# A decoder layer with routed experts on one core: tokens stored split into fp16 halves, and tiles loaded by a transposing transfer

## The chip, the cores and the metric

The kernel runs on one core of one Trainium2 chip. The metric is the device time of one execution in microseconds, lower is better. A kernel's number is the median over several executions.

## The reference, cut to what matters

Sixteen batch rows of 128 tokens with 256 features each pass through attention, a gated long convolution, and a mixture of experts. Everything is float32.

```python
x = x + _L0_attn_ref(_layernorm(x), Wq, bq, Wk, bk, Wv, bv, Wo, bo)        # 16 heads of 16
x = x + _L0_xattn_ref(_layernorm(x), k, fside_S2_0, ctx_2048, ctx_2048, 8)  # FFT convolution
x = x + _L0_ffn_ref(_layernorm(x), ...)

# _L0_ffn_ref, with 16 experts, 4 per token, inner size 176, shared inner size 704
topk_w, topk_idx = top_k(softmax(x @ gate_w.T), 4)
combine = (one_hot(topk_idx, 16) * (topk_w / topk_w.sum(-1, keepdims=True))[..., None]).sum(1)
shared = silu_mul(x @ shared_gate_up.T) @ shared_down.T * sigmoid(x @ shared_gate_vec.T)
sparse = sum over experts e of silu_mul(x @ expert_gate_up[e].T) @ expert_down[e].T * combine[:, e]
return shared + sparse
```

## The kernel before

The kernel has two stages.

**The row stage.** A batch row (128 tokens) is one tile of 128 partitions. Each engine runs a loop over steps; in a step it walks through a list of short pieces written out by hand in the table ORDER. An entry such as "nm3:5" means: in step s do the piece nm3 for row s - 5. So up to eight rows are in work at once, and an engine's queue is strictly the order of its list. Semaphores (class Signal) tie the engines: `sig.wait(eng, r)` makes the engine wait until the piece behind the signal has been done for row r. float32 operands of matmuls are split into two fp16 parts, high and low, and three products are taken. The pieces that matter here:

- On PE: cv0 to cv3 are the convolution's products for the four quads of groups (L585, L589), t5 transposes the third normalised row for routing and the shared expert (L613), pt0 to pt3 transpose probabilities (L540), at0 to at3 apply them (L552), Th0 and Th1 transpose the shared expert's inner values (L665).
- On ACT: kh0 to kh3 round the products of v and context to fp16 (kv_hi, L896), ex0 to ex3 are the exponentials (L865), nm3 is the third normalisation (L803, into x_norm of ring 2), hh0 copies inner values (L936), ph0 to ph3 copy transposed probabilities (L877).
- On POOL: kv0 to kv3 are the products of v and context (L1452), kl0 to kl3 their low parts (kv_lo, L1464), rt1 to rt3 roots for the normalisations (L1424), sk1, sk2 and sko the skip path (L1472, L1476, L1482), pg counts filled tiles (L1496), sct0 to sct3 send the normalised row to its slots.

A token has four experts, so it has four slots in the table x_slots in device memory. Slots of one expert are filled in tiles of 128. sct0 to sct3 are indirect transfers issued by POOL (L1503), each with one row of 256 float32 per token (1 KB). x_slots is cleared ahead of them by SP. The third normalised row has two buffers, and nm3 waits for the scatters of two rows back.

**The tile stage.** When all rows are done, 79 tiles are worked off. SP loads tile t from x_slots into one of eight buffers (load_tile, L451). PE transposes it into PSUM (turn_x, L747), ACT copies it out as fp16 (x_hi, L979), DVE subtracts that to get the low part (x_lo, L1373). Then come six products with the expert's gate and up weights (gate_up, L758); the expert's number is a value that PE's sequencer loads from the table of tiles (L793). ACT takes the tanh (L985), DVE forms the inner values (L1378, L1384, L1386), PE transposes them (turn_inner, L770), ACT and DVE split them (L991, L1392), PE takes the five down products (down_tile, L781 to L785), and ACT copies the result out (L998) and stores it. POOL gathers four rows per token from the stored results (L1534), DVE weighs and adds them (L1402), and SP stores the output row. On PE step s holds turn_x(s), gate_up(s - 1), the load of expert s, turn_inner(s - 2) and down_tile(s - 3).

The buffers of the tile stage lie on memory of the row stage, so the profile names them by their old names: toeplitz_hi, kv_hi and kv_lo are the loaded tiles, toeplitz_hi also the split parts, stage and kv the results, toeplitz_lo and conv_gated the gathered rows.

## Time and profile before

| | us |
|---|---|
| median of 3 executions | 634.67 |
| lowest and highest | 628.40, 638.75 |
| the profiled execution | 628.95 |
| its span, first to last instruction | 627.1 |
| busy in the span: PE, DVE, ACT, POOL | 567.6, 491.4, 415.7, 396.7 |
| mean granted clock of TensorE | 0.98 of full |

All rows further down come from that one profiled execution, and count microseconds from the start of its span. What lies between span and execution time is 1.9 us. A "busy" PE is the union of the modelled times of its matmuls; PEld is the load of weights beside them. L12 is line 12 of the kernel before.

### The profile page before, as it was taken

How to read it: one execution, taken by the hardware profiler on the slowest of the kernel's cores; microseconds unless marked ns; L12 is line 12 of the kernel's file. 1: busy time of each engine (PE TensorE's matmuls, PEld its weight loads, DVE VectorE, ACT ScalarE, POOL GpSimd, SP SyncE). 2: the span in 40 equal slices, each digit the busy share in tenths (PEclk: the TensorE clock that was granted, in tenths of full speed). 3: DMA queues.
4: the chain of work that ended last, by engine and by line, in shares of the span. 5: the costliest groups of instructions: out<-in, count | busy, mean ns of one | idle time of the engine just before them, and what ended most of it. 6: DMA issues, size and time to landing. Idle time of an engine off the chain costs nothing.

```text
span 627.1 us, 18412 instructions
## 1 busy us (share of the span) xinstructions
PE 567.6 (91%) x5801; PEld 452.2 (72%) x5801; DVE 491.4 (78%) x1516; ACT 415.7 (66%) x1060; POOL 396.7 (63%) x439
## 2 busy tenths in 40 slices
PE   0578899999999999999999999978799999999980
PEld 0257688898897898888888988965477777767750
DVE  3557788989989789899879778677577799999892
ACT  3578877778768778787687685533266666666650
POOL 1118668889888888877788878696100255465563
PEclk9989999999999999999999999999799999999996
DMA  5934343233243232342312011012445577788753
GB/s 155 305 118 119 97 148 110 84 120 106 101 135 100 89 119 85 119 136 77 104 52 94 19 68 53 18 37 92 135 136 134 164 215 220 220 240 231 207 172 97
DMA packets 55679, 78.92 MB, mean 126 GB/s; under 512 B 7330, under 2 KB 46370, under 8 KB 55588
## 3 DMA queue, kind: packets, MB, share of 16 engines
q1 hardware_dynamic: 37300, 48.51, 25.2%
q0 software_dynamic: 6912, 18.88, 10.5%
q10 hardware_dynamic: 11376, 10.36, 4.8%
q8 instruction: 51, 0.84, 0.5%
q14 instruction: 40, 0.33, 0.2%
HBM read 44.43 MB, written 33.29 MB: 124 GB/s over the span
## 4 chain that ended last, share of the span: by engine, by line
PE 80%; POOL 6%; issue 5%; DVE 2%; DMA 2%; ACT 2%; SPq 1%; POOLq 0%; DVEq 0%; ACTq 0%
PE ps L758 12%; PE ps L655 9%; PE ps L552 7%; PE ps L585 6%; PE ps L486 6%; PE ps L677 5%; PE ps L770 4%; PE ps L781 4%; PE ps L540 4%; PE ps L605 4%; PE ps L589 3%; PE ps L747 3%; POOL kv_lo L1464 2%; PE ps L513 2%; PE ps L523 2%
## 5 line engine op out<-in xcount | busy, mean ns | idle before, releaser
L1464 POOL TENSOR_TENSOR kv_lo<-kv,kv_hi 128x512 f16<-128x512 f32 x64 | 80.4, 1256 | 31.4 <-ACT kv_hi L896 31.2
L1534 POOL DMA_INDIRECT toeplitz_lo<-y_slots,slots x44 | 42.7, 971 | 87.4 <-DMA y_slots<-stage 62.6
L758 PE MATMUL ps<-w_gate_up_hi,toeplitz_hi 128*128 x316 | 85.1, 317 | 0.0
L1503 POOL DMA_INDIRECT x_slots<-x_norm,slots x64 | 69.1, 1080 | 18.9 <-issue 14.7
L1452 POOL TENSOR_TENSOR kv<-ctx_t_sb,v_t 128x512 f32<-128x512 f32 x64 | 69.1, 1088 | 15.9 <-ACT v_t L885 15.8
L865 ACT ACTIVATE probs<-ps,row_neg_max 128x128 f32<-128x128 f32 x256 | 71.6, 392 | 1.1 <-DVE row_neg_max L1070 0.9
L552 PEld LDWEIGHTS ps<-v_ones,probs_t 128*128 128x128 f32 x512 | 62.2, 192 | 2.2
L552 PE MATMUL ps<-v_ones,probs_t 128*128 128x17 f32 x512 | 60.7, 256 | 0.0
L585 PE MATMUL ps<-kv_hi,toeplitz_hi 128*128 128x128 f16 x256 | 56.3, 220 | 3.3 <-POOL kv_lo L1464 1.8
L979 ACT ACTIVATE toeplitz_hi<-ps 128x256 f16<-128x256 f32 x79 | 30.3, 383 | 42.1 <-ACT stage L998 17.9
L1424 POOL TENSOR_TENSOR ln_rstd<-ln_var,minus_half 128x1 f32<-128x1 f32 x48 | 30.4, 634 | 41.0 <-DVE ln_var L1025 39.9
L585 PE MATMUL ps<-kv_hi,toeplitz_lo 128*128 128x128 f16 x256 | 56.0, 219 | 0.0
L585 PE MATMUL ps<-kv_lo,toeplitz_hi 128*128 128x128 f16 x256 | 56.0, 219 | 0.0
L1107 DVE TENSOR_TENSOR conv_gated<-ps,ctx_t_sb 128x512 f32<-128x512 f32 x64 | 43.7, 684 | 13.8 <-PE ps L589 13.6
L1373 DVE TENSOR_TENSOR toeplitz_hi<-ps,toeplitz_hi 128x256 f16<-128x256 f32 x79 | 33.5, 424 | 24.2 <-ACT toeplitz_hi L979 20.9
L758 PE MATMUL ps<-w_gate_up_lo,toeplitz_hi 128*128 x158 | 50.1, 317 | 0.0
L1070 DVE TENSOR_REDUCE row_neg_max<-ps 128x4 f32<-128x512 f32 x64 | 43.3, 681 | 8.1 <-PE ps L529 8.1
L589 PE MATMUL ps<-kv_hi,toeplitz_lo 128*128 128x64 f16 x256 | 49.4, 193 | 0.0
L589 PE MATMUL ps<-kv_lo,toeplitz_hi 128*128 128x64 f16 x256 | 49.4, 193 | 0.0
L589 PE MATMUL ps<-kv_hi,toeplitz_hi 128*128 128x64 f16 x256 | 49.3, 193 | 0.0
L896 ACT ACTIVATE kv_hi<-kv 128x512 f16<-128x512 f32 x64 | 40.1, 626 | 9.9 <-PE ps L589 7.2
L877 ACT ACTIVATE probs_t<-ps 128x512 f32<-128x512 f32 x64 | 38.9, 612 | 11.2 <-PE ps L540 11.0
(224 smaller groups left out, 2050.2 us busy)
## 6 DMA issues: line engine op xcount, KB each, us to landing
stage<-in_w_units SPq DMA_DIRECT2D x36, 512.0 KB, 3.7
x_slots<-zeros SPq DMA_DIRECT2D x15, 512.0 KB
toeplitz_hi<-x_slots SPq DMA_DIRECT2D x40, 128.0 KB, 3.0
y_slots<-stage ACTq DMA_DIRECT2D x40, 128.0 KB, 3.3
y_slots<-kv ACTq DMA_DIRECT2D x39, 128.0 KB, 3.1
kv_hi<-x_slots SPq DMA_DIRECT2D x20, 128.0 KB
x_slots<-zeros SPq DMA_DIRECT2D x1, 2432.0 KB
kv_lo<-x_slots SPq DMA_DIRECT2D x19, 128.0 KB, 3.3
```

Source lines behind the costliest of these rows:

```text
L552: last = nc.tensor.matmul(bank("av")[:, h * (HD + 1):(h + 1) * (HD + 1)], pT[g % 2][:, s, :], v_sb[row % 2][:, h, :], start=True, stop=Tru ...
L585: nc.tensor.matmul(to, toep_w[a][:, QUADS * g + h, 0, :], kvh[b][g % 2][:, h, :, :].rearrange("p c n -> p (c n)"), start=first, stop=end, ...
L589: last = nc.tensor.matmul(to[:, 64:128], toep_w[a][:, QUADS * g + h, 1, :], kvh[b][g % 2][:, h, 0, :], start=first, stop=end, skip_group_c ...
L655: last = nc.tensor.matmul(bank(use)[:, 0:CH], xT[a][row % 2][:, kc, :], sgu[b][:, c, kc, side, :], start=first, stop=end)
L758: last = nc.tensor.matmul(psum[2 + t % 2][:, 0:2 * INTER], bxT[a][t % 2][:, kc, :], egu[b][:, bass.ds(e, 1), kc, :].rearrange("p a n -> p ...
L865: last = nc.scalar.activation(sm[g % 2][:, s, :], bank(f"sc{g}")[:, s * P:(s + 1) * P], ACT.Exp, bias=mx[row % 2][:, g, s:s + 1])
L1070: nc.vector.tensor_reduce(mx[row % 2][:, g, :], bank(f"sc{g}")[:].rearrange("p (s n) -> p s n", n=P), X, ALU.max, negate=True).then_inc(ma ...
L1107: nc.vector.tensor_tensor(to, y, cT.broadcast_to([P, QUADS, KC, SIDE, SIDE]), ALU.mult)\
L1452: nc.gpsimd.tensor_tensor(kv[g % 2][:], cs.broadcast_to([P, SIDE, SIDE, SIDE]), vs.broadcast_to([P, SIDE, SIDE, SIDE]), ALU.mult).then_inc ...
L1464: nc.gpsimd.tensor_tensor(flat(kvh[1][g % 2]), kv[g % 2][:].rearrange("p h j i -> p (h j i)"), flat(kvh[0][g % 2]), ALU.subtract).then_inc ...
L1503: pool.indirect_dma_start(out=xbuf, out_offset=bass.IndirectOffsetOnAxis(ap=slots[:, row, j:j + 1], axis=0), in_=xn[2][row % 2][:], in_off ...
L1534: pool.indirect_dma_start(out=yg[n][j], out_offset=None, in_=ybuf[0:(last_tile(row) + 1) * P], in_offset=bass.IndirectOffsetOnAxis(ap=slot ...
```

## The change

Tokens are split before they are sent. ACT copies the normalised row to fp16 (piece xs1, function split_x) right behind nm3, POOL subtracts that copy from it (piece xs2, rest_of_x), and the scatter sends both parts, 512 fp16 per token, which is 1 KB as before. In the tile stage SP's load is a transfer with transpose, which puts the four 128x128 squares of a tile (high and low, two halves of the features) with features on partitions, as the product wants them. turn_x, x_hi and x_lo are gone, and gate_up waits for the load itself. Each engine's tile loop is a step shorter, and the expert's number is loaded a step ahead. The third normalised row now has one buffer: nm3 of row r waits until xs2 and t5 of row r - 1 are done.

```diff
     "ACT":
-"kh2:4 ex2:3 nm3:5 hh0:6 ph1:3 ex3:3 xh:5 ..."
+"kh2:4 ex2:3 nm3:5 xs1:5 hh0:6 ph1:3 ex3:3 xh:5 ..."
     "POOL":
-"kv1:3 kl0:3 rt3:4 kv2:3 kl1:3 kl2:3 kv3:3 rt1:0 sk1:3 pg:5 sk2:3 kl3:3 rs:1 sko:3 sct0:5 sct1:5 "
+"kv1:3 kl0:3 rt3:4 kv2:3 kl1:3 kl2:3 kv3:3 rt1:0 sk1:3 pg:5 sk2:3 xs2:5 kl3:3 rs:1 sko:3 sct0:5 sct1:5 "
...
-        xbuf = nc.dram_tensor("x_slots", (SLOTS, E), F32, kind="Internal").ap()
+        xbuf = nc.dram_tensor("x_slots", (SLOTS, 2 * E), F16, kind="Internal").ap()
...
-        xn = [ring("x_norm0_", 1, [P, E]), ring("x_norm1_", 1, [P, E]), ring("x_norm2_", 2, [P, E])]
+        xn = [ring("x_norm0_", 1, [P, E]), ring("x_norm1_", 1, [P, E]), ring("x_norm2_", 1, [P, E])]
+        xs = ring("x_split", 2, [P, 2, E], F16)
...
             def load_tile(t):
-                t_xT.wait(sp, t - NX)
-                sp.dma_start(xg[t % NX], xbuf[t * P:(t + 1) * P, :]).then_inc(s_xg[t % NX], 16)
+                t_gu.wait(sp, t - NX)
+                sp.dma_start(xg[t % NX].rearrange("p h c n -> p (h c) n"), xbuf[t * P:(t + 1) * P, :], transpose=True)\
+                    .then_inc(s_xg[t % NX], 16)
...
-            def turn_x(t):
-                if t < 2:
-                    emptied(0 + t)
-                pe.wait_ge(s_xg[t % NX], 16 * (t // NX + 1))
-                t_xlo.wait(pe, t - 2)
-                for c in range(KC):
-                    last = nc.tensor.transpose(psum[t % 2][:, c * P:(c + 1) * P], xg[t % NX][:, c * P:(c + 1) * P], id_sb[:])
-                last.then_inc(t_xT.sem, 1)
-
             def gate_up(t):
                 if t < 2:
                     emptied(2 + t)
-                t_xlo.wait(pe, t)
+                pe.wait_ge(s_xg[t % NX], 16 * (t // NX + 1))
                 t_inner.wait(pe, t - 2)
...
-            for s in range(TILES + 3):
-                for piece, behind in ((turn_x, 0), (gate_up, 1), (turn_inner, 2), (down_tile, 3)):
+            def read_expert(t):
+                experts[t] = pe.value_load(table[0:1, t:t + 1], min_val=0, max_val=EXPERTS - 1)
+
+            read_expert(0)
+            for s in range(TILES + 2):
+                for piece, behind in ((gate_up, 0), (read_expert, -1), (turn_inner, 1), (down_tile, 2)):
...
-            def scattered(row):
+            def split_read(row):
+                xs_lo.wait(act, row - 1)
+                xn3_T.wait(act, row - 1)
+
+            def split_x(row):
+                normed[2].wait(act, row)
                 if row >= 2:
                     act.wait_ge(s_sc[row % 2], 64 * (row // 2))
-                xn3_T.wait(act, row - 2)
+                nc.scalar.activation(xs[row % 2][:, 0], xn[2][0][:], ACT.Copy).then_inc(xs_hi.sem, 1)
...
-            def x_hi(t):
-                t_xT.wait(act, t)
-                t_gu.wait(act, t - 2)
-                nc.scalar.activation(bxT[0][t % 2].rearrange("p c n -> p (c n)"), psum[t % 2][:, 0:E], ACT.Copy)\
-                    .then_inc(t_xhi.sem, 1)
-
...
-            def x_lo(t):
-                t_xhi.wait(dve, t)
-                t_gu.wait(dve, t - 2)
-                nc.vector.tensor_tensor(bxT[1][t % 2].rearrange("p c n -> p (c n)"), psum[t % 2][:, 0:E],
-                                        bxT[0][t % 2].rearrange("p c n -> p (c n)"), ALU.subtract).then_inc(t_xlo.sem, 1)
-
...
+            def rest_of_x(row):
+                xs_hi.wait(pool, row)
+                if row >= 2:
+                    pool.wait_ge(s_sc[row % 2], 64 * (row // 2))
+                nc.gpsimd.tensor_tensor(xs[row % 2][:, 1], xn[2][0][:], xs[row % 2][:, 0], ALU.subtract)\
+                    .then_inc(xs_lo.sem, 1)
+
             def scatter(j):
                 def piece(row):
                     pool.wait_ge(s_clear, 16 * (row + 1))
-                    normed[2].wait(pool, row)
+                    xs_lo.wait(pool, row)
                     slots_done.wait(pool, row)
...
 def combine_at(row):
-    return last_tile(row) + 9
+    return last_tile(row) + 8
```

What the change does to the queues, at three places. First POOL in the row stage, before, from the first low part of a row's products to the low part kl3 (v_t1 marks row 3, waits stand in brackets):

```order
L1464 TENSOR_TENSOR kv_lo0<-kv0,kv_hi0 128x512 [waits conv_ready,kv_hi]
L1452 TENSOR_TENSOR kv1<-ctx_t_sb1,v_t1 128x512 [waits kv_lo,kv_hi]
L1424 TENSOR_TENSOR ln_rstd0_0<-ln_var0_0,minus_half 128x1 [waits ln0_done,ln0_step]
L1472 TENSOR_TENSOR skip_products<-v_t1,ctx_t_sb1 128x256 [waits skip_sum,ctx_loaded1,v_t_ready]
L1496 TENSOR_TENSOR tiles_filled<-tiles_filled,tile_opened 128x16 [waits page_step]
L1476 TENSOR_TENSOR skip_products<-skip_products,skip_sb 128x256 [waits skip_one]
L1464 TENSOR_TENSOR kv_lo1<-kv1,kv_hi1 128x512 [waits conv_ready,kv_hi]
```

The same place in the new kernel:

```order
L1451 TENSOR_TENSOR kv_lo0<-kv0,kv_hi0 128x512 [waits conv_ready,kv_hi]
L1439 TENSOR_TENSOR kv1<-ctx_t_sb1,v_t1 128x512 [waits kv_lo,kv_hi]
L1411 TENSOR_TENSOR ln_rstd0_0<-ln_var0_0,minus_half 128x1 [waits ln0_done,ln0_step]
L1459 TENSOR_TENSOR skip_products<-v_t1,ctx_t_sb1 128x256 [waits skip_sum,ctx_loaded1,v_t_ready]
L1483 TENSOR_TENSOR tiles_filled<-tiles_filled,tile_opened 128x16 [waits page_step]
L1463 TENSOR_TENSOR skip_products<-skip_products,skip_sb 128x256 [waits skip_one]
L1489 TENSOR_TENSOR x_split1<-x_norm2_0,x_split1 128x256 [waits x_split_hi]
L1451 TENSOR_TENSOR kv_lo1<-kv1,kv_hi1 128x512 [waits conv_ready,kv_hi]
```

xs2 of row 1 (x_split1) now stands between sk2 and kl3 of row 3. Second, ACT in the row stage, before, from kh2 of row 2 (kv_hi0) through ex2 and nm3 of row 1 (x_norm2_1) to ex3:

```order
L896 ACTIVATE kv_hi0<-kv0 128x512 [waits conv_ready,kv_ready]
L865 ACTIVATE probs0<-ps7,row_neg_max1 128x128 [waits probs_transposed,maxed]
L865 ACTIVATE probs0<-ps7,row_neg_max1 128x128 x3
L803 ACTIVATE x_norm2_1<-x2_1,ln_shift2_1,ln_rstd2_1 128x256 [waits ln2_step]
L936 ACTIVATE inner_t0_hi<-ps5 128x384 [waits inner_transposed]
L877 ACTIVATE probs_t1<-ps4 128x512 [waits attended,probs_transposed]
L865 ACTIVATE probs1<-ps1,row_neg_max1 128x128 [waits probs_transposed,maxed]
```

The same place in the new kernel:

```order
L895 ACTIVATE kv_hi0<-kv0 128x512 [waits conv_ready,kv_ready]
L864 ACTIVATE probs0<-ps7,row_neg_max1 128x128 [waits probs_transposed,maxed]
L864 ACTIVATE probs0<-ps7,row_neg_max1 128x128 x3
L797 ACTIVATE x_norm2_0<-x2_1,ln_shift2_1,ln_rstd2_1 128x256 [waits xn3_transposed,x_split_lo,ln2_step]
L809 ACTIVATE x_split1<-x_norm2_0 128x256 [waits ln2_done]
L935 ACTIVATE inner_t0_hi<-ps5 128x384 [waits inner_transposed]
L876 ACTIVATE probs_t1<-ps4 128x512 [waits attended,probs_transposed]
```

The normalisation has two more waits, one of them for POOL's x_split_lo, and the copy stands behind it. Third, PE in the tile stage, before, from the last down product over the transposes of the next tile to its first gate and up product:

```order
L783 MATMUL ps<-w_down_rest,toeplitz_hi 128x256
L785 MATMUL ps<-w_down_rest,toeplitz_hi 128x256
L747 MATMUL ps<-identity,kv_lo 128x128 [waits tile_x_lo,tile_loaded6]
L747 MATMUL ps<-identity,kv_lo 128x128
L758 ISA [waits tile_inner,tile_x_lo]
L758 MATMUL ps<-w_gate_up_hi,toeplitz_hi 128x352
```

The same place in the new kernel:

```order
L775 MATMUL ps<-w_down_rest,toeplitz_hi 128x256
L777 MATMUL ps<-w_down_rest,toeplitz_hi 128x256
L750 ISA [waits tile_inner,tile_loaded0]
L750 MATMUL ps<-w_gate_up_hi,toeplitz_hi 128x352
L750 REGISTER_ALU
```

The transposes are gone, and the product waits for the load (tile_loaded) where it waited for the low part (tile_x_lo).

## Rows read from the trace of the kernel before

**Rows 1.** The page's busy us, share of the span and instructions of each engine:

```profile
PE 567.6 (91%) x5801; PEld 452.2 (72%) x5801; DVE 491.4 (78%) x1516; ACT 415.7 (66%) x1060; POOL 396.7 (63%) x439
```

**Rows 2.** Busy time by stretches (instructions), granted clock, DMA share, GB/s:

```profile
core 0: us, PE busy (x) PEld busy (x) DVE busy (x) ACT busy (x) POOL busy (x), PEclk, DMA share, GB/s
97.00:416.00 319.00, 316.61 (x3753) 270.95 (x3751) 268.20 (x814) 234.80 (x580) 263.22 (x285) 1.00 0.27 89
444.00:609.00 165.00, 162.39 (x1178) 113.95 (x1179) 135.60 (x447) 106.36 (x314) 63.92 (x73) 0.98 0.67 191
```

**Rows 3.** Timeline of POOL: start, us, instruction, [idle before <- what ended it]

```profile
271.16 1.15 POOL L1464 TENSOR_TENSOR kv_lo<-kv,kv_hi 128x512 f16<-128x512 f32 x1 [0.97 <-ACT kv_hi L896]
272.27 1.06 POOL L1452 TENSOR_TENSOR kv<-ctx_t_sb,v_t 128x512 f32<-128x512 f32 x1
274.65 0.55 POOL L1424 TENSOR_TENSOR ln_rstd<-ln_var,minus_half 128x1 f32<-128x1 f32 x1 [1.31 <-DVE ln_var L1025]
275.17 0.73 POOL L1472 TENSOR_TENSOR skip_products<-v_t,ctx_t_sb 128x256 f32<-128x256 f32 x1
275.86 0.22 POOL L1496 TENSOR_TENSOR tiles_filled<-tiles_filled,tile_opened 128x16 f16<-128x16 f16 x1
276.03 0.73 POOL L1476 TENSOR_TENSOR skip_products<-skip_products,skip_sb 128x256 f32<-128x256 f32 x1
```

**Rows 4.** Timeline of ACT over the same stretch:

```profile
270.45 0.63 ACT L896 ACTIVATE kv_hi<-kv 128x512 f16<-128x512 f32 x1 [0.48 <-PE ps L589]
...
271.98 0.61 ACT L803 ACTIVATE x_norm<-x,ln_shift,ln_rstd 128x256 f32<-128x256 f32 x1
272.48 0.50 ACT L936 ACTIVATE inner_t_hi<-ps 128x384 f16<-128x384 f32 x1
272.85 0.62 ACT L877 ACTIVATE probs_t<-ps 128x512 f32<-128x512 f32 x1
```

**Rows 5.** Timeline of PE over the same stretch:

```profile
270.16 0.19 PE L589 MATMUL ps<-kv_hi,toeplitz_lo 128*128 128x64 f16 x1
...
273.83 0.42 PE L613 MATMUL ps<-identity,x_norm 128*128 128x128 f32 x2
...
274.85 0.96 PE L552 MATMUL ps<-v_ones,probs_t 128*128 128x17 f32 x8
```

**Rows 6.** Timeline of POOL, the same piece for row 13:

```profile
372.25 0.73 POOL L1476 TENSOR_TENSOR skip_products<-skip_products,skip_sb 128x256 f32<-128x256 f32 x1
```

**Rows 7.** Timeline of PE, the transpose of row 12:

```profile
371.93 0.42 PE L613 MATMUL ps<-identity,x_norm 128*128 128x128 f32 x2
```

**Rows 8.** Timeline of PE, the first transpose of the tile stage:

```profile
444.80 0.66 PE L747 MATMUL ps<-identity,toeplitz_hi 128*128 128x128 f32 x2 [3.04 <-DMA toeplitz_hi<-x_slots]
...
446.69 0.47 PE L758 MATMUL ps<-w_gate_up_hi,toeplitz_hi 128*128 x1
```

**Rows 9.** Busy time in one stretch, columns as in rows 2:

```profile
444.40:451.20 6.80, 5.83 (x21) 3.55 (x22) 1.98 (x7) 1.78 (x5) 0.00 (x0) 0.50 0.65 203
```

**Rows 10.** Timeline of the tile stage, SP's queue and PE:

```profile
500.19 0.32 SPq L451 DMA_DIRECT2D toeplitz_hi<-x_slots  x1
...
501.67 0.27 PE L785 MATMUL ps<-w_down_rest,toeplitz_hi 128*128 x1
...
501.78 0.38 PE L747 MATMUL ps<-identity,kv_hi 128*128 128x128 f32 x2
...
502.00 0.31 PE L758 MATMUL ps<-w_gate_up_hi,toeplitz_hi 128*128 x1
```

**Rows 11.** Line L1373: durations min/median/max in ns, first and last start:

```profile
L1373 DVE TENSOR_TENSOR toeplitz_hi<-ps,toeplitz_hi x79: 415/425/426, 446.0 to 605.3; 128x256 f16<-128x256 f32 x79
```

**Rows 12.** Who waited for what: us in total, times, longest:

```profile
PEld ps L770 <- issue: 21.1, 75, 0.5
```

**Rows 13.** The page's DMA issues: KB each, median us to landing:

```profile
toeplitz_hi<-x_slots SPq DMA_DIRECT2D x40, 128.0 KB, 3.0
```

**Rows 14.** The chain that ended last, in order of time, two pieces:

```profile
446.69 1.94 PE ps L758 x6
451.51 0.89 PE ps L758 x6
```

More of the change, by code:

```diff
@@ L612, in t_norm3 @@
                 for c in range(KC):
-                    last = nc.tensor.transpose(bank("xT")[:, c * P:(c + 1) * P], xn[2][row % 2][:, c * P:(c + 1) * P],
+                    last = nc.tensor.transpose(bank("xT")[:, c * P:(c + 1) * P], xn[2][0][:, c * P:(c + 1) * P],
                                                id_sb[:])
@@ L714, in list_tiles @@
                 for n in range(2):
-                    last = nc.tensor.matmul(to[0:1, 128:128 + TAB], ecol_sb[:, n:n + 1], onehot[n][:], start=n == 0,
+                    last = nc.tensor.matmul(to[0:1, 128:128 + TAB], ecol_sb[:, n:n + 1], onehot[n], start=n == 0,
                                             stop=n == 1)
@@ L1403, in combine @@
                                                op0=ALU.mult, op1=ALU.add).then_inc(combined.sem, 1)
-            for s in range(TILES + 3):
-                for piece, behind in ((x_lo, 0), (gate_tile, 1), (inner_lo_tile, 2)):
+            for s in range(TILES + 2):
+                for piece, behind in ((gate_tile, 0), (inner_lo_tile, 1)):
                     if 0 <= s - behind < TILES:
@@ L1413, in _ @@
                 for j in range(TOP):
[L1414 removed]
+                    if combine_at(row) + j >= TILES + 2:
                         combine(row, j)
@@ L1510, in _ @@
             pool.wait_ge(s_filled, 1)
-            pieces = {"rs": rope_sin, "sk1": skip_one, "sk2": skip_two, "sko": skip_out, "pg": fill_tiles, "c2": weigh_slot}
+            pieces = {"rs": rope_sin, "sk1": skip_one, "sk2": skip_two, "sko": skip_out, "pg": fill_tiles, "c2": weigh_slot, "xs2": rest_of_x}
             for n in range(3):
```

36 lines of the change are left out of this document (16 added, 20 removed), and 4 rows, old and new, of the table ORDER.

## The prediction

> **What bounds the kernel now.** I read the page's busy times first, then the table by stretches, then the timelines of POOL, ACT and PE over one batch row in the middle of the run, and last the tile stage. PE is busy 91% of the span and is ahead of every other engine [rows 1]. By stretches there are two stages that matter: from 97 to 416 us, where the sixteen batch rows pass through attention, convolution, routing and the shared expert, PE is busy 316.61 of 319.00 us, and in the tile stage from 444 to 609 us it is busy 162.39 of 165.00 [rows 2]. So in both stages PE sets the pace, and whatever makes PE wait is paid in full, while work taken from ACT, DVE or POOL pays nothing by itself. The reader should see one more thing in the timelines: engines take their work strictly in the order written, so it matters where in its queue a piece stands, not only how long it is.
>
> **The tile stage: what is removed.** The 79 tiles come one every 2.04 us: the subtraction L1373 that each had starts at 446.0 for the first and 605.3 for the last, 159.3 us over 78 steps [rows 11]. Inside one tile PE starts the last matmul of the down product at 501.67, the two transposes L747 at 501.78 and the first gate and up product at 502.00, so the transposes hold PE 0.22 us [rows 10]. They go, and 79 x 0.22 = 17.4 us go with them. ACT's copy and DVE's subtraction of each tile go too. They lay beside PE's work, and neither engine becomes late by losing work. One thing may come on top: PE now waits 21.1 us in 75 places ahead of L770 with the cause "issue" [rows 12], and what stands ahead of it is the load of the expert's number. With the wait for x_lo gone ahead of the gate and up product, PE's sequencer can run further ahead and hide some of it. Bounds: 0 and 21; I take 3, as the load stays in the same place. At the stage's head PE waits 3.04 us for the first load (444.80), and then goes through transposes, copy and subtraction before the first product at 446.69 [rows 8, 9]. In the new kernel the product follows the landing, 1.9 us earlier, less whatever the transposing transfer takes longer. I take 1.5. Sum of the stage: 17.4 + 3 + 1.5 = 22 us gained, between 17 and 40.
>
> **The tile stage: what is added.** The load is now a transposing transfer of the same 128 KB. No row shows one. A plain one takes 0.32 us of SP's queue [rows 10] and lands after 3.0 us [rows 13]. Load t + 8 is issued when product t is done, seven periods of 1.78 us ahead of its use, so landing later costs nothing up to some 12 us. What counts is how often SP can issue one. The nearest row is 0.32 us, the far bound is one at a time, 3.0 us, and it decides only above the new period, 2.04 - 0.26 = 1.78 us. I take no cost and keep the far bound as a rival. The Trainium skill (DMA: Bandwidth & Descriptors, Latency and other measured facts) gives a DMA transpose an effective 261 GB/s; an estimate from it is 0.50 us for 128 KB, which would leave the sum as it is. The Trainium skill (VectorE: DVE Perf Modes, The three transpose paths) speaks against the change: 1309 ns for one 128x128 square through the crossbar and 390 ns on TensorE. A tile has four such squares, an estimate of 5.2 us a tile if they went one behind the other, 79 x 5.2 = 411 us for the stage. No row here shows either.
>
> **The row stage: two pieces and one wait.** ACT gets a copy to fp16 (xs1) right behind the third normalisation (nm3), and POOL a subtraction (xs2) behind the skip product sk2 of a later row. The copy is 128x256: between half of L896's 0.63 us, 0.32, and 0.63 itself [rows 4]; I take 0.38. The subtraction is between half of L1464's 1.15, 0.58, and L1476's 0.73 for the same elements [rows 3]; I take 0.68. POOL has idle time for that (263 of 319 us busy [rows 2]). But the normalised row now has one buffer instead of two, and so ACT's nm3 of row r waits until POOL's xs2 of row r-1 is through. Where does that stand? POOL does xs2(r-1) behind sk2(r+1), as the order in the section on the change shows.
>
> In the trace, nm3 of row 8 starts at 271.98 [rows 4], and PE transposes its result at 273.83 [rows 5]. POOL's sk2 of row 9, behind which xs2 of row 7 would stand, runs from 276.03 to 276.76 [rows 3]. That is later than PE's need. And POOL can't come earlier. Its pieces ahead of sk2 hang on ACT's kv_hi at 270.45, which hangs on PE's first convolution product, whose last matmul starts at 270.16 and is over at 270.35 [rows 3 to 5]. So the new chain from there is: kv_hi to 271.08; kv_lo from 271.16 to 272.31; kv to 273.33; the root (0.55), 273.85; the skip product (0.73, overlapping a little), 274.55; tiles_filled, 274.7; sk2, 275.45; xs2, 276.1; nm3 (0.08 + 0.61), 276.8; PE's transpose at 276.9 instead of 273.83. Difference 3.1 us. In this row POOL also waited 1.31 us for DVE's ln_var [rows 3]; with that wait kept it is 276.76 + 0.68 + 0.08 + 0.61 + 0.05 = 278.2, difference 4.35. For the transpose of row 12 there is neither that wait nor a root: sk2 of row 13 runs from 372.25 to 372.98 [rows 6], xs2, nm3 and the hand-over give 374.4 against PE's 371.93 [rows 7], difference 2.5. PE has nothing else to do meanwhile, since it takes its work in order, and the chain hangs on PE's own earlier work, so the loss comes again with every row and isn't caught up. What is late next: behind nm3 on ACT stand xs1, inner_t_hi and probs_t, for which PE's L552 at 274.85 waits, 1.02 us behind its transpose [rows 4, 5]. ACT took 273.47 - 271.98 = 1.49 us from nm3's start to that end, and takes 0.28 more with xs1 between (ends overlap by 0.1), 1.77 against 0.61 + 0.05 + 1.02 = 1.68. That, and the exponentials behind it, cost PE some 0.3 us a row.
>
> Places: rows 1 to 14 (row 0 has nobody ahead of it; for row 15 POOL has no row behind it). Three late ones at 2.5 and eleven between 3.1 and 4.35, where I take 3.6, as DVE has more slack in a longer row and its wait will shrink: 7.5 + 39.6 = 47. With 14 x 0.3 = 4 it is 51 us, between 42 and 59.
>
> **The clock.** PE would stand idle 2.5 to 4.4 us in one piece in each row. Here the only long pause of PE beside full work is the one of 3.04 us ahead of 444.80 [rows 8], and the granted clock is 0.50 from 444.4 to 451.2 [rows 9]; six products of L758 take 1.94 us there and 0.89 behind [rows 14]. A low stretch of 6.8 us costs 3.4 us of full-speed work where PE would else be busy, so 14 places cost between 0 and 48 us. The pause here came behind lighter work than a row has. I take a little under half, 22. The Trainium skill (TensorE: Matmul & The Clock Gate, Part 1) has the clock at half after idleness and back at full once the engine is busy; by that rule each of these pauses could cost its low stretch, and the trace agrees at its one pause.
>
> **Sum.** The profiled execution took 628.95 us (span 627.1). 628.95 + 51 + 22 - 22 = 680. The median of the three runs, 634.67, is 5.7 above the profiled execution, and one of them lies below it; I add 2 and say 682.
>
> **The rivals.** (a) The transfer paces the tile stage. For it: a transfer of a new kind, on a queue that has to issue 79 of them. Against it: the plain one takes 0.32 us of the queue and the engines that move bytes are 0.67 busy in this stage [rows 2]. At one landing after the other, 3.0 us a tile, the stage takes 79 x 3.0 = 237 us in place of 161; the gain of 22 falls away, 76 come on top: 628.95 + 51 + 22 + 76 = 778. It decides from 1.78 us a tile.
> (b) The wait between POOL and ACT doesn't bite: nm3 finds xs2 of the row ahead done, since POOL's queue comes to run further ahead than in this trace. Price: none of the 51 and 22, so 628.95 - 22 + 3 for the added pieces = 610, faster. It decides from the point where xs2 ends before PE wants its transpose, 2.5 us earlier than the chain above gives in the cheapest row. For it speaks only that POOL has idle time in each row; against it that this time lies in waits on ACT and DVE [rows 3].
> (c) The wait bites, but the clock holds at full speed: 628.95 + 51 - 22 = 658. For it: PE is at full work in all but the pause.
> (d) The wait bites and each pause takes the full low stretch: 628.95 + 51 + 48 - 22 = 706.
>
> **How the numbers follow.** The wait bites with the transfer hidden: 0.83. Inside it (c) has 0.23, the forecast between them 0.38 and (d) 0.22. (a) has 0.10, (b) 0.07. Low end: 658 less 10 for the low bounds of the stall and of the tile stage, 648. High end: 706 plus 8 for the high bound of the stall, 714. Outside are (a), (b) and small tails. About 2% is what a measurement of this kernel can tell from no change. Faster by more is (b) alone, 0.07; within 2% (up to 641.5) would need the 51 to shrink to under 35 with no clock cost, 0.02 out of the 0.83; the rest, 0.91, is slower.
>
> **What would show it.** In the new profile: ACT's nm3 with idle time ahead of it ended by POOL's x_split, in 14 rows; PE's transpose of x_norm2 with idle time of 2.5 to 4.4 us ended by ACT's x_norm; a batch row of 28 us or more in place of the 24.5 here (371.93 less 273.83, four rows [rows 5, 7]); a granted clock below 1.00 between 97 us and the tile stage; tiles every 1.78 us and no idle time of PE ended by x_slots behind the first. I am wrong if PE still comes to its transposes every 24.5 us (then b), if tiles come every 2 us or more with PE waiting for loads (a), and wrong in the size if the clock does otherwise than I took.

## The result, and the profile after

The changed kernel takes 734.08 us (median of 10 runs, 731.97 to 738.04), the kernel before 633.16 us on the same chips (10 runs): a ratio of 1.1625, with a 95% interval of 1.1585 to 1.1664. The forecast was 682 us, with a range of 648 to 714. The sign and the place are as predicted, the size isn't. The profiled execution took 732.91 us, with a span of 731.0 and a mean granted clock of 0.883.

First the place. In the changed kernel the waits of PE, and in them the row that the prediction asked for, read so (total us, times, longest):

```profile
PE ps L614 <- ACT x_norm L797: 45.4, 14, 4.2
PE ps L750 <- DMA toeplitz_hi<-x_slots: 4.2, 1, 4.2
PE ps L666 <- ACT probs_t L876: 2.7, 5, 0.5
```

POOL over one row, in the stretch that answers to [rows 3]:

```profile
269.91 1.16 POOL L1451 TENSOR_TENSOR kv_lo<-kv,kv_hi 128x512 f16<-128x512 f32 x1 [0.31 <-ACT kv_hi L895]
271.02 1.07 POOL L1439 TENSOR_TENSOR kv<-ctx_t_sb,v_t 128x512 f32<-128x512 f32 x1
273.07 0.55 POOL L1411 TENSOR_TENSOR ln_rstd<-ln_var,minus_half 128x1 f32<-128x1 f32 x1 [0.97 <-DVE ln_var L1018]
...
274.44 0.72 POOL L1463 TENSOR_TENSOR skip_products<-skip_products,skip_sb 128x256 f32<-128x256 f32 x1
275.12 0.67 POOL L1489 TENSOR_TENSOR x_split<-x_norm,x_split 128x256 f16<-128x256 f32 x1
```

and ACT and PE behind it, in answer to [rows 4, 5]:

```profile
275.88 0.60 ACT L797 ACTIVATE x_norm<-x,ln_shift,ln_rstd 128x256 f32<-128x256 f32 x1 [5.01 <-issue]
276.51 0.42 ACT L809 ACTIVATE x_split<-x_norm 128x256 f16<-128x256 f32 x1
```

```profile
272.56 0.19 PE L590 MATMUL ps<-kv_hi,toeplitz_lo 128*128 128x64 f16 x1
276.53 0.62 PE L614 MATMUL ps<-identity,x_norm 128*128 128x128 f32 x2 [3.78 <-ACT x_norm L797]
```

xs2 of the row ahead ends at 275.79, nm3 starts 0.09 us later, and PE comes to its transposes at 276.53 after 3.78 us with nothing to do. The same holds in all 14 rows: nm3 starts 0.08 or 0.09 us behind the end of xs2. ACT's idle time ahead of nm3 is put down to "issue" in 13 of these rows and to POOL's x_split in one only; the starts in time show what it waited for. Reading the name alone would have missed it.

Second, the clock. At or just behind every one of the 14 pauses a stretch at 0.50 begins, that is at 1.2 GHz in place of 2.4. Busy time, granted clock, DMA share and GB/s of the changed kernel in the row stage, in four of these stretches, their sum over all 14, and in the tile stage [rows 2, 9]:

```profile
core 0: us, PE busy (x) PEld busy (x) DVE busy (x) ACT busy (x) POOL busy (x), PEclk, DMA share, GB/s
97.00:416.00 319.00, 282.14 (x2753) 232.02 (x2751) 206.09 (x605) 185.84 (x458) 196.59 (x220) 0.84 0.23 76
...
109.40:116.20 6.80, 6.30 (x26) 4.90 (x27) 2.58 (x6) 5.02 (x13) 0.34 (x1) 0.50 0.32 113
140.10:157.20 17.10, 15.93 (x88) 12.91 (x89) 5.07 (x14) 9.48 (x23) 5.83 (x7) 0.50 0.23 82
...
276.60:283.40 6.80, 6.80 (x27) 5.00 (x28) 2.71 (x7) 4.48 (x12) 0.91 (x1) 0.50 0.18 64
307.40:317.60 10.20, 8.55 (x34) 6.51 (x34) 2.72 (x7) 5.96 (x15) 2.18 (x4) 0.50 0.21 70
...
sum 132.90, PE 123.74 PEld 97.23 DVE 50.56 ACT 73.31 POOL 34.05; mean PE 8.84 PEld 6.94 DVE 3.61 ACT 5.24 POOL 2.43
...
566.00:711.00 145.00, 142.18 (x995) 92.42 (x994) 106.91 (x360) 82.65 (x230) 62.33 (x70) 1.00 0.95 210
```

In the fourteen stretches PE was busy 123.74 us, and at full clock half of that would have done: 62 us lost, an estimate. Nine stretches last 6.8 us, as the one of [rows 9], but two last 10.2 and three 17.1.

Third, the tile stage. The first product starts at 562.01, after 4.25 us of idle time [rows 8], and SP's queue and the waits ahead of L762 read, in answer to [rows 10, 12] (for L451 the duration in ns, min/median/max, first and last start):

```profile
L451 SPq DMA_TRANSPOSE toeplitz_hi<-x_slots x40: 1188/1241/2332, 558.5 to 690.6; - x40
```

```profile
562.01 0.47 PE L750 MATMUL ps<-w_gate_up_hi,toeplitz_hi 128*128 x1 [4.25 <-DMA toeplitz_hi<-x_slots]
```

```profile
PEld ps L762 <- issue: 26.8, 74, 1.0
```

The transposing load holds SP's queue for 1.24 us against 0.32, and it is hidden. But the tiles come every 1.87 us in the median, not every 1.78. (The periods in this text are the differences between the starts of the first product of each tile, in the timeline of PE; before they are 2.01 in the median and 2.04 in the mean.) From the first product to PE's end the stage took 446.7 to 610.4 = 163.7 us before and takes 562.0 to 714.7 = 152.7 us after: 11 us gained.

### The profile page after: what moved, and what is told of

The parts are those of the page before. It is cut to its first block, busy times and chain, and to the rows that moved or that the text cites. A ratio compares the mean times of both kernels' runs of the same rounds, so it can differ in the third digit from the quotient of the medians.

```text
span 731.0 us, 17763 instructions
## 1 busy us (share of the span) xinstructions
PE 620.1 (85%) x5643; PEld 480.0 (66%) x5643; DVE 466.3 (64%) x1437; ACT 401.2 (55%) x997; POOL 398.1 (54%) x455
## 2 busy tenths in 40 slices
DMA packets 87277, 78.90 MB, mean 108 GB/s; under 512 B 49042, under 2 KB 77970, under 8 KB 87188
## 4 chain that ended last, share of the span: by engine, by line
PE 60%; issue 19%; POOL 10%; ACT 5%; DVE 3%; DMA 2%; SPq 1%; POOLq 0%; ACTq 0%; DVEq 0%
PE ps L750 10%; PE ps L553 7%; PE ps L487 6%; PE ps L656 6%; PE ps L762 4%; PE ps L773 4%; PE ps L541 3%; PE ps L678 3%; POOL kv_lo L1451 3%; PE ps L586 2%; PE ps L606 2%; POOL kv L1439 2%; ACT probs L864 2%; POOL x_slots L1497 2%; PE ps L524 1%
## 5 line engine op out<-in xcount | busy, mean ns | idle before, releaser
L553 PEld LDWEIGHTS ps<-v_ones,probs_t 128*128 128x128 f32 x512 | 83.6, 247 | 4.3 <-issue 2.7
L1497 POOL DMA_INDIRECT x_slots<-x_split,slots x64 | 70.3, 1099 | 18.6 <-issue 15.4
L553 PE MATMUL ps<-v_ones,probs_t 128*128 128x17 f32 x512 | 79.4, 296 | 0.0
L797 ACT ACTIVATE x_norm<-x,ln_shift,ln_rstd 128x256 f32<-128x256 f32 x32 | 19.2, 600 | 78.4 <-issue 60.0
L586 PE MATMUL ps<-kv_lo,toeplitz_hi 128*128 128x128 f16 x256 | 57.8, 226 | 0.0
L978 ACT ACTIVATE stage<-ps 128x176 f32<-128x176 f32 x79 | 25.1, 318 | 50.7 <-PE ps L750 47.1
L1070 DVE RECIPROCAL softmax_recip<-ps 128x16 f32<-128x16 f32 x16 | 4.1, 258 | 76.4 <-PE ps L553 76.4
L1365 DVE SCALAR_TENSOR_TENSOR stage<-stage,ps 128x176 f32<-128x176 f32 x79 | 26.7, 338 | 40.6 <-ACT stage L978 40.4
L541 PE MATMUL ps<-identity,probs 128*128 128x128 f32 x256 | 49.7, 329 | 3.3 <-ACT probs L864 3.2
L1254 DVE TENSOR_TENSOR inner_t_lo<-ps,inner_t_hi 128x384 f16<-128x384 f32 x32 | 17.7, 556 | 52.9 <-ACT inner_t_hi L935 52.1
```

Of the source, the lines that this page charges most:

```text
L541: last = nc.tensor.transpose(bank(f"pt{g}")[:, s * P:(s + 1) * P], sm[g % 2][:, s, :], id_sb[:])
L553: last = nc.tensor.matmul(bank("av")[:, h * (HD + 1):(h + 1) * (HD + 1)], pT[g % 2][:, s, :], v_sb[row % 2][:, h, :], start=True, stop=Tru ...
L586: nc.tensor.matmul(to, toep_w[a][:, QUADS * g + h, 0, :], kvh[b][g % 2][:, h, :, :].rearrange("p c n -> p (c n)"), start=first, stop=end, ...
L1497: pool.indirect_dma_start(out=xbuf, out_offset=bass.IndirectOffsetOnAxis(ap=slots[:, row, j:j + 1], axis=0), in_=xs[row % 2][:].rearrange( ...
```

## The experiments

**One number altered: the split a row ahead.**

```diff
-rt1:0 sk1:3 pg:5 sk2:3 xs2:5 kl3:3
+rt1:0 sk1:3 pg:5 sk2:3 xs2:4 kl3:3
```

> The changed kernel with one number altered: POOL's xs2 stands at the same place of its list but for the row after (xs2:4 in place of xs2:5), so it follows nm3 of its own row directly and nm3 of the next row finds it long done. Theory (the wait nm3 <- xs2 of the row ahead makes PE pause, and the pauses drop the clock): PE's idle pieces of 2.2 to 4.2 us ahead of its transpose L614 go, the granted clock of the row stage is back at 0.98 or more, the row period back at 24.5 to 25 us; 733 - 48 - 66 = about 617 us, faster than before (633). Rival (the added copy and subtraction load ACT and POOL too much, or the scatters and the transposing loads slow the stage): still 700 us or more. POOL may wait about 1 us longer ahead of kl3; if that reaches PE through kv_lo it is up to 14 us more, 631.

Measured: 624.6 us against 632.5, ratio 0.9888 (0.9817 to 0.9959). The order of POOL around it is unchanged, but xs2 now follows the nm3 of its own row: in this version's timelines xs1 ends at 252.12 on ACT, and on POOL

```profile
255.47 0.72 POOL L1463 TENSOR_TENSOR skip_products<-skip_products,skip_sb 128x256 f32<-128x256 f32 x1
256.16 0.67 POOL L1489 TENSOR_TENSOR x_split<-x_norm,x_split 128x256 f16<-128x256 f32 x1
256.90 1.15 POOL L1451 TENSOR_TENSOR kv_lo<-kv,kv_hi 128x512 f16<-128x512 f32 x1
```

so it is done some 19 us ahead of the next nm3. PE's transposes come at 253.21 and 277.66, every 24.5 us as before [rows 5, 7], and the table by stretches has PE at 317.53 of 319.00 us:

```profile
97.00:416.00 319.00, 317.53 (x3732) 270.66 (x3730) 270.51 (x819) 241.12 (x600) 270.77 (x297) 1.00 0.28 89
```

The whole loss hangs on where xs2 stands. The added copy, subtraction and scatters cost the row stage nothing. The two profiled executions, of the changed kernel and of this one, are 108.9 us apart (732.91 less 623.97), and the pauses (45.4), the waits for probs_t (2.7) and the low clock (62) add up to 110.

**Two buffers, xs2 left where it is.**

```diff
-ring("x_norm2_", 1, [P, E])
+ring("x_norm2_", 2, [P, E])
...
-                xs_lo.wait(act, row - 1)
-                xn3_T.wait(act, row - 1)
+                xs_lo.wait(act, row - 2)
+                xn3_T.wait(act, row - 2)
```

> The changed kernel with xs2 where it is, but with two buffers for the third normalised row, so that nm3 waits for the split of two rows back. (To make room the block of zeros that clears the slots is half as large and is read twice, and the causal mask is loaded into the second buffer ahead of its first use.) Theory (the single buffer with the late xs2 is the cause, not the order of POOL's work by itself): the pauses ahead of L614 go and the time is the same as with the split a row ahead, 605 to 630 us. Rival (POOL's late work, not the buffer): still 700 us or more.

Measured: 624.37 us, ratio 0.9885 (0.9824 to 0.9946), clock 1.00 from 97 to 416 us. POOL's late subtraction is harmless with a second buffer: it takes both, the single buffer and the late place.

**The wait alone, in the kernel before.**

```diff
-sk1:3 pg:5 sk2:3 kl3:3
+sk1:3 pg:5 sk2:3 xs2:5 kl3:3
...
                 xn3_T.wait(act, row - 2)
+                xs_lo.wait(act, row - 1)
...
+            def rest_of_x(row):
+                normed[2].wait(pool, row)
+                nc.gpsimd.tensor_tensor(spare, xn[2][row % 2][:], zeros[:], ALU.subtract).then_inc(xs_lo.sem, 1)
```

The subtraction writes into spare, a buffer whose content nobody needs by then.

> The kernel before with nothing of the change but the wait: POOL gets a subtraction of 128x256 at the place of xs2, with a result that nobody reads, and nm3 of row r waits for that of row r-1. Tiles go and are loaded as before. Theory (the row stage's loss is all from this wait, about 48 us of pauses and 66 us of half clock in 14 rows): 633 + 114 = about 745 us, with the tile stage as before (165 us); PE pauses 2.2 to 4.2 us ahead of L613 in 14 rows and the clock of the stretch from 97 to 416 us is 0.80 to 0.90. Rival (part of the loss comes from the new scatter, fp16 copy or loads): well under 745, 650 to 710 us.

Measured: 742.78 us, ratio 1.1709 (1.1634 to 1.1784), against 745 expected. Its waits have the same row:

```profile
PE ps L615 <- ACT x_norm L805: 47.2, 14, 4.3
```

The profiled execution of this version took 756.0, 13 us above the median, so its clock isn't read here. With nothing of the change but this wait and the subtraction that it waits for, the kernel loses 110 us.

**The pause filled with work that nobody uses.**

```diff
-                normed[2].wait(pe, row)
                 free(pe, "xT", row)
+                for n in range(12 if 0 < row < NB - 1 else 0):
+                    nc.tensor.matmul(bank("xT")[:, 0:512], id_h[:], masks_sb[:, 0:4, :].rearrange("p a n -> p (a n)"),
+                                     start=True, stop=True)
+                normed[2].wait(pe, row)
```

> The changed kernel, but PE runs 12 matmuls of 128x512 (about 2.6 us) ahead of its wait for nm3, into the bank that the transposes overwrite; they compute nothing that is used. The wait stays as long as it is, PE is busy in most of it. Theory (half of the loss and more is the clock that falls after PE has stood idle): the granted clock of the row stage is back at 0.97 or more, what is left is the pause of about 3.4 us in 14 rows; 733 - 66 = about 667 us. Rival (the clock falls for another reason, or the stage is slow by the wait alone): 725 us or more with the clock at 0.85.

Measured: 694.08 us (691.17 to 700.04), ratio 1.0989. The clock from 97 to 416 us is 0.97 against 0.84. The rows of its PE (a group's busy us and mean ns, then idle time before it) give the rest:

```profile
L613 PE MATMUL ps<-masks,identity_fp 128*128 128x512 f16 x168 | 38.6, 379 | 0.0
L617 PE MATMUL ps<-identity,x_norm 128*128 128x128 f32 x30 | 6.4, 296 | 10.9 <-ACT x_norm L800 10.8
```

Filler 38.6 and remaining pause 10.8 are 49 us, against 45.4 of pause before; 6.7 us more are waits of L669 for probs_t; and 23.9 us at half clock are left, worth 12. The sum, 68, stands against 70.5 measured between the spans of this version and of the one with the split a row ahead (692.6 less 622.1). The expected 667 was 27 too low, of which the last 24 us of low clock are 12. Three more terms are some 4 each: the longer fill, the waits behind nm3, and a price of the clock of 66 that is 62. The direction is shown: PE busy with useless work in most of the same pause saves 40 us, so it is PE's standing idle that brings the clock down.

**Every second row only.** (From the version with two buffers.)

```diff
-                xs_lo.wait(act, row - 2)
-                xn3_T.wait(act, row - 2)
+                xs_lo.wait(act, row - 2 + row % 2)
+                xn3_T.wait(act, row - 2 + row % 2)
```

> The version with two buffers for the third normalised row, but nm3 of odd rows waits for xs2 of the row ahead as the changed kernel does; even rows wait two rows back. Seven of the fourteen pauses stay. Theory (each pause costs its own length and its own low stretch of the clock, whatever its neighbours do): 624.4 + 7 x (3.3 + 4.6) = about 680 us, between 670 and 690, rows of 24.5 and of about 32 us in turn. Rivals: a free row lets POOL and ACT get ahead, so that the next pause is shorter: under 665 us; or the clock needs more than one pause to fall, and it holds: about 624 + 7 x 3.3 = 647 us.

Measured: 678.67 us, ratio 1.0693 (1.0623 to 1.0762), against 680. Seven pauses of 22.5 us in all, and seven low stretches with 64.8 us in all, worth 32: 55 of the 55.7 us between the spans. Pauses are independent of each other, each with its own price. The rows came in lengths of 27 to 32 us, not 24.5 and 32 in turn: the pause lies ahead of PE's transpose and its low stretch behind it, so the two fall into different rows.

**Shorter pauses: xs2 behind the root, and behind kv3.**

```diff
-kv3:3 rt1:0 sk1:3 pg:5 sk2:3 xs2:5 kl3:3
+kv3:3 rt1:0 xs2:5 sk1:3 pg:5 sk2:3 kl3:3
```

> The changed kernel with xs2 moved ahead of three of POOL's pieces, right behind the root rt1 (xs2 starts some 1.5 us earlier after the same kv_hi), one buffer as in the change. Theory (the pause is the chain of POOL's pieces between kv_hi and xs2, and is as long as these are): pauses of 0.8 to 2.7 us in 14 rows, 1.5 us shorter than in the change; 21 us less for the pauses. Whether the clock falls at pauses of 2 us no trace has shown yet: if it falls as before, 733 - 21 = 712 us; if it holds in half of the rows, 733 - 21 - 33 = 680; if it holds in all, 733 - 21 - 66 = 646. I take 680.

```diff
-kv3:3 rt1:0 sk1:3 pg:5 sk2:3 xs2:5 kl3:3
+kv3:3 xs2:5 rt1:0 sk1:3 pg:5 sk2:3 kl3:3
```

> The changed kernel with xs2 moved four pieces ahead, right behind the product kv3, one buffer as in the change; 3.0 us earlier after the same kv_hi. Theory (pause = the chain from kv_hi to xs2, and a pause of 0.7 us or more still drops the clock in part of the rows, as the version behind rt1 showed): pauses of 0 to 1.2 us, about 6 us in all, against 24 there. If the clock falls at pauses this short as it did at 0.7 to 2.6 us, 624.6 + 6 + some 40 = 670 us; if it holds, 631 us. I take 640, as in most rows the pause is under 1 us.

Measured: 706.7 us (ratio 1.115, 1.1077 to 1.1222; its profiled execution took 695.7, 11 us less than its other five) and 670.85 us (ratio 1.0617, 1.0551 to 1.0682). The 680 and 640 that I took both fell; the cases "the clock falls as before" were nearest. In both versions nm3 starts 0.08 us behind the end of xs2 in all 14 rows, so the same wait decides. Its pauses shrink from 45.4 us to 23.9, as expected, and to 14.3, where I had expected 6:

```profile
PE ps L614 <- ACT x_norm L797: 23.9, 14, 2.6
...
PE ps L666 <- ACT probs_t L876: 5.2, 10, 0.5
```

```profile
PE ps L614 <- ACT x_norm L797: 14.3, 14, 2.1
...
PE ps L666 <- ACT probs_t L876: 6.4, 12, 0.5
```

The pauses of four versions, by length, with those at or behind which the granted clock fell to 0.50 before the next pause:

```
pause, us     changed kernel   every second row   behind the root   behind kv3
2.0 to 4.2    14 of 14         7 of 7             7 of 7            1 of 1
1.1 to 1.8    -                -                  2 of 5            4 of 4
0.3 to 0.8    -                -                  1 of 2            1 of 9
low in all    132.9 us         64.8 us            78.5 us           37.4 us
```

The third column comes from the one execution that took 11 us less than the others, so a usual one may have more low clock than it shows. Other pauses bear on the middle line too: in the version with the filler three of the eight pauses left at 0.94 to 1.59 us have a low stretch behind them, and in the kernel before PE waits 1.17 and 0.92 us ahead of L585 at 412 and 414 us with the clock at full.

In the version behind kv3 the first stretch has four pauses of 0.70 or 0.71 us and no fall, the second four pauses of 1.44 to 2.12 us and four stretches of 6.8 us each:

```profile
97.00:208.00 111.00, 106.05 (x1230) 88.77 (x1229) 93.83 (x274) 82.03 (x206) 87.66 (x98) 1.00 0.30 96
208.00:330.00 122.00, 113.02 (x1160) 93.16 (x1160) 87.46 (x252) 79.20 (x193) 84.86 (x93) 0.89 0.28 88
```

**The tile stage, from the version with the split a row ahead.** First a plain load:

```diff
-sp.dma_start(xg[t % NX].rearrange("p h c n -> p (h c) n"), xbuf[t * P:(t + 1) * P, :], transpose=True)
+sp.dma_start(xg[t % NX].rearrange("p h c n -> p (h c n)"), xbuf[t * P:(t + 1) * P, :])
```

> The version with the split a row ahead (624.6 us; its tiles come every 1.87 us in the median), with each tile loaded by a plain transfer of the same 128 KB in place of the transposing one. What it leaves out is the transposition, so the products multiply slots that are not turned. Theory (the transposing load is hidden behind PE's work but for the first): the median period stays 1.87 us, the outliers of 2.2 to 2.8 us go, the first tile lands some 1.4 us earlier; 624.6 - 1.4 - 3 = about 620 us. Rival (the transposing transfers pace the tiles, with 1.2 to 1.9 us of SP's queue each): the median period falls to 1.78 us or less, 615 us or less.

Measured: 622.29 us, median period 1.87, and PE waits 3.2 us for the first load against 4.4. The transposing load costs some 2 us in all, 1.2 of it at the head; the rest is less than these few runs can tell. Then the expert's number left out:

```diff
-                experts[t] = pe.value_load(table[0:1, t:t + 1], min_val=0, max_val=EXPERTS - 1)
+                experts[t] = t % EXPERTS
```

> The version with the split a row ahead, but PE takes the expert of tile t as t modulo 16 instead of loading its number from the table; what it leaves out is the choice of the right expert's weights. Theory (the missing gain of the tile stage, 1.87 us a tile against my 1.78, is the load of the number, which PE's sequencer now shows more of, since the transposes that stood behind it are gone): the waits of 25 us ahead of L762 with the cause issue go, the period falls by 0.1 to 0.3 us to 1.55 to 1.77, 624.6 - 8 to -24 = 601 to 617 us. Rival (the idle time of the weight load is no time of the products, and the period is set by the matmuls' own lengths): period 1.85 or more, 623 us or more.

Measured: 613.53 us, median period 1.66. The load of the number costs 0.21 us of each tile. The version's mean period is 1.80, though, with single tiles of 2.1 to 3.8 us. With both edits together:

> The version without the load of the expert's number (613.5 us; median period 1.66, mean 1.80 us), with plain loads of the same bytes in place of the transposing ones. It leaves out the transposition of the tiles and the choice of the expert. It asks whether the transposing loads, which don't bind at 1.87 us a tile, begin to at 1.66. Theory (they do: single tiles of 2.5 to 3.8 us come where transposing loads, gathers and stores meet): mean period 1.70 us, 613.5 - 8 - 1.3 = 604 us. Rival (the long tiles come from the gathers and stores alone): mean 1.80 and 612 us.

Measured: 607.09 us, and the mean period 1.67: the long tiles are gone (the longest behind the first three is 1.79). So the transposing loads, hidden at 1.87 us a tile, cost 6.4 us at 1.66 by the medians. It is rather more in the tile stage alone: in the profiled executions it took 145.0 us from the first product to PE's end and takes 134.8 now, but this version came to its first row 3.6 us later. A part of the way goes over the gathers: in the version without the number DVE waits for gathered rows 11.5 us, in this one 5.1. That the gathers are the whole of it isn't shown.

Moving the load, and loading four numbers at once, were to show a cheaper way:

```diff
-                for piece, behind in ((gate_up, 0), (read_expert, -1), (turn_inner, 1), (down_tile, 2)):
+                for piece, behind in ((gate_up, 0), (turn_inner, 1), (read_expert, -1), (down_tile, 2)):
```

> The version with the split a row ahead, with the load of the expert's number moved behind the transposes of the inner product (L762) instead of ahead of them. Theory (the load's price, 0.21 us a tile, arises where the sequencer comes to it with little work queued behind it): there are fewer matmuls to run out of behind the two transposes than behind the six products, so the load is shown more, not less: 2.0 us a tile or more, 634 us. Rival (any other place hides it): 1.75 us a tile, 615 us.

```diff
-                experts[t] = pe.value_load(table[0:1, t:t + 1], min_val=0, max_val=EXPERTS - 1)
+                if t % 4 == 0:
+                    n = min(4, TILES - t)
+                    _, values = nc.values_load_multi_w_load_instructions(table[0:1, t:t + n], engines=[pe.engine],
+                                                                         min_val=0, max_val=EXPERTS - 1)
+                    experts.update(zip(range(t, t + n), values))
```

> The version with the split a row ahead, with the experts' numbers of four tiles loaded together, one tile ahead of the first of them, every fourth tile. Theory (the price is that of an access, not of a number): the median period falls from 1.87 to 1.66 us, as with no load at all, with one longer tile in four; the gain is most of the 11 us that leaving the loads out gave: 624.6 - 8 = 616 us. Rival (each number's registers and bounds cost the sequencer the same however they are loaded): 622 us or more.

Measured: 626.68 us with a period of 1.88, and 629.99 us with three tiles of 1.66 and a fourth of 2.7 to 3.0, mean 1.97. For the move both cases that I gave fell, since the place makes hardly any difference (waits of 25.2 us ahead of L762 become 23.5 ahead of L773). For the four at once the theory fell and the rival stands: the access isn't the price. The sequencer's rows of that version are (ns min/median/max)

```profile
L783 PEldq FUSED_REGOPS  x79: 146/146/165, 450.1 to 602.3; - x79
L783 PEldq SEQ_ASSERT  x79: 18/18/24, 450.4 to 602.5; - x79
L783 PEldq TENSOR_LOAD <-conv_gated x20: 328/336/892, 449.6 to 600.8; - x20
```

that is one access of 0.34 us, but 0.16 us for the bounds of each number. Four come together, more than the six queued products of 0.15 us cover, and PE stands still:

```profile
523.72 0.41 PE L762 MATMUL ps<-identity,stage 128*128 128x128 f32 x2 [0.88 <-issue]
```

So the bounds were left off, tile by tile:

```diff
-                experts[t] = pe.value_load(table[0:1, t:t + 1], min_val=0, max_val=EXPERTS - 1)
+                experts[t] = nc.values_load(table[0:1, t:t + 1], engines=[pe.engine], min_val=0, max_val=EXPERTS - 1,
+                                            skip_runtime_bounds_check_because="the table holds experts alone")
```

> The version with the split a row ahead, with the expert's number loaded tile by tile as there, but without the two instructions behind each load that assert its bounds (0.23 us of PE's sequencer beside 0.30 for the load). All of the computation stays. Theory (the sequencer's time per tile is what is shown: four numbers at once cost as many instructions, and the one long tile in four took 2.8 us, so the price is per instruction and not per access): the median period falls from 1.87 to about 1.66 to 1.70 us, 624.6 - 11 to -8 = 614 to 617 us, the fastest full version. Rival (the price is the access of 0.30 us): period 1.80 or more, 621 us or more.

Measured: 614.85 us, ratio 0.9727 (0.9668 to 0.9786), the fastest complete version. It leaves out the bounds of the number alone. The median period is 1.66, the mean 1.77, with the same long tiles as above. PE waits for DVE in some of them, and DVE for the gathers:

```profile
PE ps L762 <- DVE stage L1374: 3.9, 5, 1.5
...
DVE conv_gated L1390 <- DMA conv_gated<-y_slots,slots: 3.1, 3, 2.0
```

Last, the kernel before without the number, with e = t mod 16:

> The kernel before, with the expert of a tile taken as t modulo 16 instead of loaded; it leaves out the choice of the right expert. The loads cost 0.21 us a tile in the changed tile stage. Theory (the transposes that the change removes covered a part of the load, and so their removal gave 0.14 us a tile in place of 0.22: the other 0.08 went to the load): here leaving the loads out gives 0.13 us a tile, period 2.01 to 1.88 us, 633 - 10 = 623 us. Rival (the removed transposes were never worth 0.22 us, and the load costs the same in both kernels): period 1.80, 633 - 16 = 617 us.

Measured: 618.81 us, ratio 0.9798 (0.9728 to 0.9867), which lies between the 623 of the theory and the rival's 617; the period decides. Its median falls from 2.01 to 1.88, as the theory has it; the mean falls by 0.16, from 2.04 to 1.88. The two changed versions with plain loads have means of 1.90 with the number and 1.67 without, 0.23 apart: by the mean, too, the number costs 0.07 us a tile less where the transposes stand. Its tiles begin at 520.79 and 522.67, with the two transposes L747 0.22 us ahead of the first product:

```profile
522.45 0.38 PE L747 MATMUL ps<-identity,kv_lo 128*128 128x128 f32 x2
522.67 0.31 PE L758 MATMUL ps<-w_gate_up_hi,toeplitz_hi 128*128 128x352 f16 x1
```

## Why the prediction was wrong, step by step

The kernels without the number settle the tile stage: 1.88 with the transposes, 1.66 without.

- **Tile stage, the transposes (0.22 us a tile, 17.4 us): right as PE's time, not as a gain.** 1.88 less 1.66 is 0.22. With the load of the number in place the gain is 2.01 less 1.87, 0.14 a tile, 11 us.
- **Tile stage, "I take 3, as the load stays in the same place": the sign was wrong.** I took the shorter wait list as cover for the load. The removed transposes were themselves the cover: the load costs 0.13 us a tile before and 0.21 after, 79 x 0.08 = 6 us lost and not 3 gained. The starts in the traces agree. With the transposes the sequencer begins the load (TENSOR_LOAD) 0.22 us behind the start of the tile's first product, in the median, and without them 0.30 us behind it, so it comes 0.08 us later for the same six products to hide. What stood in [rows 12] as 21.1 us of idle time of the weight load was partly hidden, and only leaving the load out showed how much.
- **Tile stage, the head (1.5): nothing that shows.** From the last transpose of x_norm2 to the first product it takes 18.3 us before and 18.5 after. From the issue of the first load to that product it takes 4.17 us before (442.52 to 446.69) and 3.49 after (558.52 to 562.01), 0.7 gained, but the load is issued 0.9 later behind that transpose; what puts it off stays open. The stage gave 11 us of the 22.
- **Tile stage, the transfer: right.** The far bound of 3.0 us a tile didn't come; the queue is held 1.24 us and the period stays at 1.87. The Trainium skill (DMA: Bandwidth & Descriptors, Latency and other measured facts) led to an estimate of 0.50 us for these bytes; the row has 1.24 us of queue, 2.5 times that. The other rule weighed (the Trainium skill, VectorE: DVE Perf Modes, The three transpose paths), 5.2 us a tile if four squares go one behind the other, isn't borne out, with tiles every 1.87 us.
- **Row stage, the wait: right in place, chain and size.** 14 rows, 45.4 us of pause, and 2.7 us of L666 waiting for probs_t behind xs1: 48 against 51. Two buffers, the split a row ahead and the wait alone show it from three sides.
- **Row stage, the clock: the step that failed.** I took 22 us and bounded it at 14 x 3.4 = 48. It is 62. This is the term that put the time outside the range. Two errors: I gave each pause a little less than even odds to bring a low stretch down, because the one of [rows 9] came behind lighter work, and it came 14 times of 14; and I took the length of that one stretch, 6.8 us, as the most, where five were 10.2 or 17.1. With 62 in place of 48 the high end of the range falls as well.
- **The sum again, with what was measured:** 628.95 + 48 + 62 - 11 = 728 against 732.91 for the profiled execution. 4 of the missing 5 us lie ahead of the first row, where PE's first transpose of x_norm2 comes at 83.1 in place of 79.0. That is no part of the change: the kernel before without the number has it at 82.0, the one with the wait alone at 84.4.

The rivals can be judged. Rival (a), the transfer paces the tiles, is excluded: behind the first tile PE waits for no load. Rival (c), the clock holds, is excluded by fourteen stretches at 0.50. Rival (d) was nearest, its 706 still short by the clock (14 us) and the tile stage (11). Rival (b) describes the version with the split a row ahead: 610 was its price, 624.0 is its profiled execution. Its tile stage gained 9 us and not 22, its first row came 3.7 later, and the 3 that I added for the new pieces weren't needed.

What stays open: what makes a low stretch 3.4, 6.8, 10.2, 13.7 or 17.1 us long, and why pauses of 1.1 to 1.8 us brought the clock down behind some rows and not others. The versions differ in the length of the pauses and in what PE does around them, and no run here held all else fixed.

## What to carry to other kernels

When a change takes a buffer away, write down who frees the last one and where that piece stands in its engine's own order, for the step in which the next writer comes: here one number in that order was worth 109 us, and a second buffer the same. Price a pause of a busy PE at its own length plus the low stretch behind it (here 45 and 62 us), don't take the length of the one stretch that a trace shows for the most, and don't count on a somewhat shorter pause to keep the clock (pauses of 2.0 us lost it every time). And a transpose or product that is removed may have been the cover of something in the same sequencer; what is gained then is less than its own time, until the covered work is made cheaper too.

## What the runs showed of the hardware

- Pauses of 2.0 to 4.2 us of PE in otherwise full work dropped the clock to half every time (29 of 29), for 3.4 to 17.1 us; pauses of 0.7 us mostly didn't. With the pause filled by matmuls that nobody uses the clock was 0.97 against 0.84. The Trainium skill (TensorE: Matmul & The Clock Gate, Part 1) has the clock at half after idleness and back at full once the engine is busy; the traces agree that it falls and rises so, with 62 us as what that costs here, and show that it can stay at half for 17.1 us with PE busy in 15.93 of them.
- A transposing load of 128 KB holds SP's queue for 1.19 to 2.7 us (1.24 in the median) where a plain one takes 0.32, and PE waited 4.4 us for the first against 3.2. It moves in small pieces: the page of the changed kernel counts 49042 packets under 512 B, that of the kernel before 7330.
- A number loaded into PE's registers costs its sequencer 0.30 us for the access and 0.17 us for the bounds (FUSED_REGOPS 0.15, SEQ_ASSERT 0.02), and the products queued ahead cover a part of that: 0.30 alone is free at a period of 1.66 us, 0.47 costs 0.21 a tile.
- PE's first transpose of x_norm2 comes at 79.0 to 86.8 us from one version to another. The kernel before and the one without the number differ in the tile stage alone, and have 79.0 and 82.0, so differences of 3 us there say nothing of an edit.
